# Extra bf16 products on TensorE between the units of three stages, and raw time steps in three PSUM banks instead of four

## The chip, the cores and the metric

The kernel runs on one core of a Trainium2 chip. The metric is the device time of one execution in microseconds (us), as the median of several runs.
## The reference, cut to what matters

Input: 16 sequences of 256 tokens with 128 features in float32, so 4096 tokens, or 32 tiles of 128. Two layers:

```python
# layer 0
x = x + mamba2(rmsnorm(x))          # dt = softplus(rmsnorm(x) @ dt_w + dt_bias), 4 heads
...                                 # token memory, gate
x = layernorm(x)
x = x + experts(layernorm(x) * ln_w + ln_b)     # router: 8 experts, the best 1, and a shared expert
# layer 1
x = layernorm(x + attention(x))     # 16 heads
x = layernorm(x + experts(x))       # router: 8 experts, the best 2, and a shared expert
```

None of the added products takes part in the result: nothing reads their output.

## The kernel before, in words

The program is a row of stages, each a block of five engine programs written out by hand. Semaphores order the engines within a block. Blocks end with a branch on each engine, and between some of them `released` places a barrier of all engines.

**prepare** (lines 92 to 331). The 32 tiles of tokens are eight units of four tiles. ScalarE squares a quarter of the input, VectorE (DVE) sums and scales it into `XN4` (`scaled(u)`), with GpSimd's power in between. TensorE's `turned(u)` transposes the four tiles of a unit into one of four banks of PSUM (line 291), ScalarE's `kept(u)` copies them to `XNT`, and TensorE's `dt_raw(u)` multiplies them by four columns of weights (line 300), the raw time steps, into a small part of a bank. VectorE's `dt_copied(u)` fetches those from PSUM (line 175). TensorE works one unit ahead: `turned(u + 1)` stands before `dt_raw(u)`. VectorE's program has in between: the conversion of the identity to bf16 (`IDB`, line 191), the selector `SEL` (line 197, 8192 columns), and the scaling of weights. After the last unit VectorE and ScalarE compute softplus and TensorE the running sums (lines 313 to 330). Then comes the barrier, and the stage **mamba** begins (its first products are on line 742).

**ffn_tokens** (lines 896 to 983, called once in each layer; called the token stage here). Again eight units of four tiles: TensorE transposes (line 979), ScalarE copies to `XNT` (line 961), TensorE multiplies by the router's eight columns (`logits(u)`, line 969), here one unit behind. VectorE copies the logits of half the tokens at a time to `LOG` (line 954). In layer 0 VectorE first computes the tokens of a unit, `XF` (lines 944 and 949), and TensorE waits for them; in layer 1 the tokens are there already, and TensorE starts after the barrier.

**experts** follows at once: VectorE picks the experts from `LOG`, TensorE works on the shared expert (lines 1341 and 1349) and counts (lines 1356 and 1357), and VectorE's positions `POS` let GpSimd scatter the rows.

A transpose of this kind is one matmul record in the trace, a float32 product two.

Of the kernel before, what the change touches and what calls it, by code (L numbers as in the profile page):

```python
# [12 lines left out]
P = 128  # L13
B, T, D = 16, 256, 128
NT = B * T // P
TT = T // P
EPS = 1e-5
MH, MP = 4, 64
# [4 lines left out]
TURNS = B // SLOTS  # L23
# [60 lines left out]
    engine.nop(nofuse=True)  # L84

def spread(ap, n):

    return ap.unsqueeze(2).broadcast_to((ap.shape[0], ap.shape[1], n))

def prepare(nc, sb, ps, sem, dram, k):

    SLOT4, QUARTERS, Q = 4, 4, NT // 4
    XN4 = sb("XN4", [P, SLOT4, 4, D])
    SQ = sb("SQ", [P, SLOTS, Q, D])
    MS = sb("MS", [P, NT])
# [7 lines left out]
    IDB = k.IDB  # L105
    psb = ps[:].bitcast(BF16)

    s_id, s_few = sem("ident_loaded"), sem("few_weights_loaded")
    s_c, s_wa, s_f = sem("const_loaded"), sem("wa_loaded"), sem("router_loaded")
    s_x = [sem(f"x_loaded{q}") for q in range(QUARTERS)]  # L110
    s_pow, s_zt = sem("power_set"), sem("zero_tile")
    s_sq, s_ms, s_rs, s_xn, s_tr, s_ev, s_dt, s_dtc = (sem(n) for n in (
        "squares", "mean_square", "rstd", "xn", "xn_transposed", "xn_kept", "dt_raw", "dt_copied"))
    s_mk, s_mkc, s_prod, s_w = sem("mk"), sem("mk_copied"), sem("products"), sem("weights_scaled")
# [11 lines left out]
        return ps[:, 512 * (u % SLOT4) + a:512 * (u % SLOT4) + z]  # L126

    def dt_bank(u, t=0, n=4):
        at = 512 * (SLOT4 + u % SLOT4) + MH * t
        return ps[:, at:at + MH * n]  # L130

    with nc.Block() as block:
# [25 lines left out]
        def _(dve):  # L158
# [14 lines left out]
            def dt_copied(u):  # L173
                dve.wait_ge(s_dt, u + 1)
                nc.vector.tensor_copy(DTR[:, 4 * u:4 * u + 4, :], dt_bank(u).rearrange("p (t h) -> p t h", h=MH)
                                      ).then_inc(s_dtc, 1)

            mean_square(0)
            mean_square(1)
            scaled(0)  # L180
# [6 lines left out]
                scaled(u)  # L187
            dt_copied(0)
            dve.wait_ge(s_c, 16)
            dve.wait_ge(s_id, 16)  # L190
            nc.vector.tensor_copy(IDB[:], k.c("ident"))
            nc.vector.tensor_copy(k.LATER[:], k.c("later"))
            link(nc.vector.tensor_copy(k.TID[:], k.c("tid")))
            dve.wait_ge(s_zt, 1)
            nc.vector.tensor_copy(k.Z[:].bitcast(U32)[:, :, D], k.TID[:, NT:NT + TILES])
            dt_copied(1)
            nc.vector.tensor_copy(k.SEL[:], k.c("sel")[0:96].unsqueeze(2).broadcast_to((96, TURNS * MH, T)))
            for u in range(2, 4):
                dt_copied(u)
            dve.wait_ge(s_wa, 32)  # L200

# [82 lines left out]
        @block.tensor  # L284
        def _(pe):
            def turned(u):
                pe.wait_ge(s_xn, u + 1)
                if u >= SLOT4:
                    pe.wait_ge(s_ev, u - SLOT4 + 1)
                for t in range(4):  # L290
                    last = nc.tensor.transpose(turned_bank(u, P * t, P * t + P), XN4[:, u % SLOT4, t, :], k.c("ident"))
                last.then_inc(s_tr, 1)

            def dt_raw(u):
                pe.wait_ge(s_ev, u + 1)
                if u >= SLOT4:
                    pe.wait_ge(s_dtc, u - SLOT4 + 1)
                for t in range(4):
                    at = 512 * u + P * t
                    last = nc.tensor.matmul(dt_bank(u, t, 1), k.XNT[:, at:at + P], k.w("dtw"), start=True, stop=True)  # L300
                last.then_inc(s_dt, 1)

            pe.wait_ge(s_id, 16)
            turned(0)
            pe.wait_ge(s_few, 16)
            for u in range(UNITS):
                if u + 1 < UNITS:
                    turned(u + 1)
                dt_raw(u)

            pe.wait_ge(s_wa, 32)
            pe.wait_ge(s_ev, UNITS)
            nc.tensor.matmul(ps[0:64, 1024:1152], k.w("kwt")[0:64], k.w("summ")[0:64], start=True, stop=True)
            nc.tensor.matmul(ps[:, 1536:1664], k.w("vwt")[0:64], k.w("summ")[0:64], start=True,
                             stop=True).then_inc(s_mk, 1)
            pe.wait_ge(s_dtc, UNITS)
            pe.wait_ge(s_mkc, 1)

            nc.tensor.matmul(ps[:, 2048:2176], MK[:], k.w("qw")[0:64], start=True, stop=True)
            nc.tensor.matmul(ps[:, 2560:2688], k.w("summ")[0:64], k.w("vwt")[0:64], start=True, stop=True)  # L320
            nc.tensor.matmul(ps[:, 2688:2816], VWT[:], k.w("g2"), start=True, stop=True).then_inc(s_prod, 1)
            pe.wait_ge(s_spd, 3)
            pe.wait_ge(s_c, 16)
            nc.tensor.matmul(ps[:, 0:64], k.c("tri"), LA2[:, 0], start=True, stop=True)
            nc.tensor.matmul(ps[:, 64:128], k.c("tri"), LA2[:, 1], start=True, stop=False)
            nc.tensor.matmul(ps[:, 64:128], k.c("ones"), LA2[:, 0], start=False, stop=True).then_inc(s_cum, 1)
            pe.wait_ge(s_parts, 1)
            for h2 in range(SLOTS):
                for t in range(TT):
                    last = nc.tensor.transpose(psb[0:96, h2 * 1024 + t * P:h2 * 1024 + t * P + P],  # L330
                                               SPLIT[:, t * SLOTS + h2], IDB[:])
            last.then_inc(s_cumt, 1)

# [565 lines left out]
def ffn_tokens(nc, sb, ps, sem, k, layer):  # L901

    norm = layer == 0
    X = k.X
    router = k.cf("router0" if norm else "router1")
    BANKS = 4
    VAR = sb("VAR", [P, NT])
    XW = sb("XW", [P, SLOTS, 4, D])
    s_var, s_rstd, s_link = sem("variance"), sem("rstd"), sem("links")
    s_xw, s_xf, s_tr, s_kept, s_lg = (sem(n) for n in (  # L910
        "tokens_weighted", "tokens", "turned", "turned_kept", "logits"))
    tokens = k.XF if norm else X

    def unit(t, u):
        return t[:, 4 * u:4 * u + 4, :]

    def tbank(u, a=0, z=512):
        return ps[:, u % BANKS * 512 + a:u % BANKS * 512 + z]

    def logit(n, z=1):  # L920
        at = 512 * (BANKS + n // (NT // 2)) + NE * (n % (NT // 2))
        return ps[:, at:at + NE * z]

    with nc.Block() as block:  # L924
        @block.gpsimd
        def _(pool):
            if norm:
                pool.wait_ge(s_var, 1)
                for g in range(NT // 8):
                    v = VAR[:, 8 * g:8 * g + 8]  # L930
                    nc.gpsimd.tensor_tensor(v, v, k.POWER[:, 0:8], ALU.pow).then_inc(s_rstd, 1)

        @block.vector
        def _(dve):
            if norm:
                link = Links(dve, s_link)
                link(nc.vector.tensor_tensor(VAR[:], k.RSTD[:], k.RSTD[:], ALU.mult))
                nc.vector.tensor_scalar(VAR[:], VAR[:], -EPS, 1.0 + EPS, ALU.mult, ALU.add).then_inc(s_var, 1)
                for u in range(UNITS):
                    dve.wait_ge(s_rstd, u // 2 + 1)  # L940
                    if u >= SLOTS:
                        dve.wait_ge(s_xf, u - SLOTS + 1)
                    for t in range(4):
                        last = nc.vector.scalar_tensor_tensor(
                            XW[:, u % SLOTS, t], X[:, 4 * u + t, :], VAR[:, 4 * u + t:4 * u + t + 1], k.cf("lnw"),
                            ALU.mult, ALU.mult)
                    last.then_inc(s_xw, 1)
                    dve.wait_ge(s_xw, u + 1)
                    nc.vector.tensor_tensor(unit(tokens, u), XW[:, u % SLOTS],
                                            k.cf("lnb").unsqueeze(1).broadcast_to((P, 4, D)), ALU.add).then_inc(s_xf, 1)  # L950
            for half in range(2):
                dve.wait_ge(s_lg, half + 1)
                at = NT // 2 * half
                nc.vector.tensor_copy(k.LOG[:, :, at:at + NT // 2],
                                      logit(at, NT // 2).rearrange("p (n e) -> p e n", e=NE))

        @block.scalar
        def _(act):
            for u in range(UNITS):
                act.wait_ge(s_tr, u + 1)  # L960
                nc.scalar.activation(k.XNT[:, 512 * u:512 * u + 512], tbank(u), ACT.Copy).then_inc(s_kept, 1)

        @block.tensor
        def _(pe):
            def logits(u):
                pe.wait_ge(s_kept, u + 1)
                for t in range(4):
                    n = 4 * u + t
                    last = nc.tensor.matmul(logit(n), k.XNT[:, P * n:P * n + P], router, start=True, stop=True)
                if u % (UNITS // 2) == UNITS // 2 - 1:  # L970
                    last.then_inc(s_lg, 1)

            for u in range(UNITS):
                if norm:
                    pe.wait_ge(s_xf, u + 1)
                if u >= BANKS:
                    pe.wait_ge(s_kept, u - BANKS + 1)
                for t in range(4):
                    last = nc.tensor.transpose(tbank(u, P * t, P * t + P), unit(tokens, u)[:, t, :], k.c("ident"))
                last.then_inc(s_tr, 1)  # L980
                if u:
                    logits(u - 1)
            logits(UNITS - 1)
# [1256 lines left out]
```

## Time and profile before

| what | value |
|---|---|
| median of 3 runs | 1065.31 us (1064.55 to 1069.82) |
| the profiled execution's own time | 1064.26 us |
| its span, first to last instruction | 1062.4 us |
| TensorE busy | 878.1 us, 83% of the span |
| VectorE busy | 714.3 us, 67% |
| ScalarE, GpSimd busy | 507.1 us (48%), 480.2 us (45%) |
| TensorE's mean granted clock | 0.900 |

### The profile page before, as it was taken

The numbers are of one execution on the slowest core, as the hardware profiler recorded it, in microseconds if no ns is written. First come the engines' busy times: TensorE is split into PE (matmuls) and PEld (weight loads), VectorE is DVE, ScalarE is ACT, GpSimd is POOL, SyncE is SP. The second block draws the span as 40 slices with busy tenths as digits, with TensorE's granted clock in tenths as the row PEclk, the third lists the DMA queues.
The fourth block names the chain that finished last, engine by engine and source line by source line (L and its number), as shares of the span: only waits on it lengthen the run. The fifth ranks groups of instructions, "written<-read, shape, count | busy, mean of one in ns | idle before, by whom it ended". The sixth has DMA issues, their size and how long they took to land. (4 is left out here: it accounts for less than half of the span.)

```text
span 1062.4 us, 25235 instructions
## 1 busy us (share of the span) xinstructions
PE 878.1 (83%) x8753; PEld 718.8 (68%) x8753; DVE 714.3 (67%) x1936; ACT 507.1 (48%) x1055; POOL 480.2 (45%) x668
## 2 busy tenths in 40 slices
PE   6699999999986988991668888888886987999940
PEld 5578788888864878991445555555554877999940
DVE  6478889888974664565587777777751356566546
ACT  3344554445531212662636666666664211666524
POOL 4020122112221156564574666676521077777763
PEclk9999999999985589996778999999998688999975
DMA  8420000000000012323672233223100012333515
GB/s 304 175 126 1 0 0 0 0 0 0 0 0 1 13 35 60 91 77 94 161 128 45 48 58 58 50 52 63 34 4 1 0 49 73 96 99 100 172 49 155
DMA packets 65130, 65.75 MB, mean 62 GB/s; under 512 B 12448, under 2 KB 57632, under 8 KB 63984
## 3 DMA queue, kind: packets, MB, share of 16 engines
q1 hardware_dynamic: 52080, 44.13, 15.8%
q0 software_dynamic: 12960, 20.37, 7.2%
q8 instruction: 61, 1.00, 0.4%
q14 instruction: 29, 0.24, 0.1%
HBM read 27.41 MB, written 24.03 MB: 48 GB/s over the span
## 5 line engine op out<-in xcount | busy, mean ns | idle before, releaser
L1762 DVE TENSOR_REDUCE attention_MXA<-ps 128x4 f32<-128x1024 f32 x128 | 154.9, 1223 | 47.4 <-PE ps L1914 47.1
L1829 ACT ACTIVATE XNT<-ps 128x512 f32<-128x512 f32 x256 | 140.6, 596 | 77.6 <-PE ps L1917 76.3
L1109 POOL DMA_INDIRECT by_token<-experts_ZS,experts_ID x117 | 113.0, 965 | 51.9 <-DVE experts_ZS L1243 33.0
L1103 POOL DMA_INDIRECT sorted<-experts_ZS,POS x96 | 94.4, 984 | 91.2 <-DVE POS L1181 62.5
L1381 PE MATMUL ps<-experts_XGT,experts_WC 128*128 128x128 f32 x936 | 125.2, 278 | 0.2 <-DVE experts_XGT L1230 0.2
L1593 POOL DMA_DIRECT2D ROWS<-QK x192 | 108.1, 566 | 35.0 <-issue 10.2
L1381 PEld LDWEIGHTS ps<-experts_XGT,experts_WC 128*128 128x128 f32 x936 | 115.3, 194 | 0.5 <-DVE experts_XGT L1230 0.5
L1905 PE MATMUL ps<-ROWS 50*128 50x256 bf16 x512 | 105.3, 286 | 12.3 <-DMA ROWS<-QK 8.6
L1909 PE MATMUL ps<-ROWS 53*128 53x256 bf16 x512 | 101.3, 276 | 0.7 <-ACT XNT L1829 0.5
L1914 PE MATMUL ps<-SI,DL 64*128 64x64 bf16 x1024 | 97.4, 195 | 0.0
L1917 PE MATMUL ps<-SI,DL 64*128 64x64 bf16 x1024 | 93.7, 190 | 0.0
L1914 PEld LDWEIGHTS ps<-SI,DL 64*128 64x128 bf16 x1024 | 86.2, 99 | 5.6
L451 POOL TENSOR_TENSOR mamba_YSQ<-mamba_YSQ 128x256 f32<-128x256 f32 x16 | 11.8, 734 | 164.6 <-ACT mamba_YSQ L679 164.6
L1917 PEld LDWEIGHTS ps<-SI,DL 64*128 64x128 bf16 x1024 | 83.2, 96 | 3.2
L1943 PE MATMUL ps<-XNT,attention_VSA 128*9 128x256 f32 x1024 | 68.3, 385 | 18.2 <-DVE attention_YAA L1770 16.9
L1905 PEld LDWEIGHTS ps<-ROWS 50*128 50x128 bf16 x512 | 47.6, 95 | 48.4 <-issue 17.3
L1316 ACT ACTIVATE experts_SG<-ps 128x256 f32<-128x256 f32 x117 | 44.8, 383 | 67.5 <-PE ps L1381 65.8
L1243 DVE COPY experts_ZS<-ps 128x128 f32<-128x128 f32 x117 | 34.2, 292 | 62.2 <-PE ps L1389 59.7
L1310 ACT ACTIVATE experts_WC<-W 128x512 f32 x117 | 72.3, 622 | 5.0 <-issue 4.5
L1389 PE MATMUL ps<-WD,experts_HG 128*128 x468 | 71.3, 276 | 1.1 <-DVE experts_HG L1235 1.1
L1341 PE MATMUL ps<-XNT,W 128*128 128x256 f32 x256 | 70.6, 426 | 1.3 <-PEq L924 1.3
L1389 PEld LDWEIGHTS ps<-WD,experts_HG 128*128 128x128 f32 x468 | 61.5, 192 | 1.5 <-issue 1.5
(295 smaller groups left out, 2190.1 us busy)
## 6 DMA issues: line engine op xcount, KB each, us to landing
sorted<-Z SPq DMA_DIRECT2D x3, 2580.0 KB, 13.5
experts_XG<-sorted SPq DMA_DIRECT2D x117, 64.5 KB
ROWS<-QK SPq DMA_DIRECT2D x192, 32.0 KB
ROWS<-QK POOLq DMA_DIRECT2D x192, 32.0 KB, 8.2
W<-w SPq DMA_DIRECT2D x2, 2304.0 KB, 15.6
experts_ZS<-by_token SPq DMA_DIRECT2D x6, 512.0 KB, 5.5
WD<-wd SPq DMA_DIRECT2D x2, 1152.0 KB, 19.8
X<-x SPq DMA_DIRECT2D x4, 512.0 KB, 5.6
```

Of the source, the lines that this page charges most:

```text
L1103: nc.gpsimd.indirect_dma_start(out=xs[c], out_offset=bass.IndirectOffsetOnAxis(ap=k.POS[:, c, n:n + 1], axis=0), in_=ZS[c][:, n], in_offse ...
L1109: nc.gpsimd.indirect_dma_start(out=ys[c], out_offset=bass.IndirectOffsetOnAxis(ap=ID[:, g:g + 1], axis=0), in_=OG[:, g % RING, 0:D], in_of ...
L1310: nc.scalar.activation(WC[:, g % KEPT_W], W1[:, bass.ds(one, 1), :].rearrange("p a f -> p (a f)"), ACT.Copy).then_inc(s_wc, 1)
L1381: last = nc.tensor.matmul(bank(p, i * P, i * P + P), WC[:, g % KEPT_W, i * P:i * P + P], XGT[:, p], start=True, stop=True)
L1389: last = nc.tensor.matmul(bank(p, 2 * P, 3 * P), HG[:, p, f * P:f * P + P], WD[:, bass.ds(one, 1), f].rearrange("p a f -> p (a f)"), start ...
L1593: engine.dma_start(k.RW[r:r + AD, i, p, :, at], k.QK[64 * hh:64 * hh + 64, i, PAIRS[c][i], cols]).then_inc(s, 16)
L1762: nc.vector.tensor_reduce(MX[:, p].rearrange("p t (b a) -> p b t a", b=2)[:, :, :, m], ps[:, 1024 * (m % 2):1024 * (m % 2) + 1024].rearran ...
L1829: nc.scalar.activation(PR[:, h // 4 % 2, other % 4], bank(1, h), ACT.Exp, scale=BASE[other % 2]).then_inc(s_ex, 1)
L1905: nc.tensor.matmul(o1, k.RW[r1, 0, p1, i1 // 2, x1 * T + t * P:x1 * T + t * P + P], k.RW[r1, 1, p1, i1 // 2, x1 * T:x1 * T + T], start=Tru ...
L1909: nc.tensor.matmul(o2, k.RW[r2, 1, p2, h2 // 2, x2 * T + t * P:x2 * T + t * P + P], k.RW[r2, 0, p2, h2 // 2, x2 * T:x2 * T + T], start=Tru ...
L1914: last1 = nc.tensor.matmul(o1[:, at:at + HROWS], k.DL[d1, 0, m], k.SI[d1, i1 // 2], start=False, stop=(m == 1))
L1917: last2 = nc.tensor.matmul(o2[:, at:at + HROWS], k.DL[d2, 1, m], k.SI[d2, h2 // 2], start=False, stop=(m == 1))
```

## The change

A helper `idle_products(nc, k, out, times)` issues products of the bf16 identity with itself, repeated over 512 columns, into the last bank of PSUM. They stand at these places on TensorE: 8 at the start of prepare, behind a new wait for the bf16 identity; 2 in each of its eight units, before `dt_raw`; 4, 4 and 8 at three places of its end; 12 at the start of the token stage of layer 1 (none in layer 0); and 2 in each unit of both token stages, behind the transposes. The last bank must be free for that, so the raw time steps of prepare rotate over three banks, and `dt_raw(u)` waits for the copy of unit u - 3 where it waited for u - 4. On VectorE the conversion of the identity moves to the start of prepare, and `SEL` is made in two halves, with a copy of raw time steps behind each.

```diff
+def idle_products(nc, k, out, times):
+
+    for _ in range(times):
+        nc.tensor.matmul(out, k.IDB[:], k.IDB[:].unsqueeze(1).broadcast_to((P, out.shape[-1] // P, P)),
+                         start=True, stop=True)
...
     def dt_bank(u, t=0, n=4):
-        at = 512 * (SLOT4 + u % SLOT4) + MH * t
+        at = 512 * (SLOT4 + u % SLOT3) + MH * t
         return ps[:, at:at + MH * n]
...
+            dve.wait_ge(s_id, 16)
+            nc.vector.tensor_copy(IDB[:], k.c("ident")).then_inc(s_idb, 1)
             mean_square(0)
             mean_square(1)
             scaled(0)
...
             dt_copied(0)
             dve.wait_ge(s_c, 16)
-            dve.wait_ge(s_id, 16)
-            nc.vector.tensor_copy(IDB[:], k.c("ident"))
             nc.vector.tensor_copy(k.LATER[:], k.c("later"))
...
             dt_copied(1)
-            nc.vector.tensor_copy(k.SEL[:], k.c("sel")[0:96].unsqueeze(2).broadcast_to((96, TURNS * MH, T)))
             for u in range(2, 4):
+                half = slice(TURNS * MH // 2 * (u - 2), TURNS * MH // 2 * (u - 1))
+                nc.vector.tensor_copy(k.SEL[:, half], k.c("sel")[0:96, half].unsqueeze(2).broadcast_to((96, TURNS * MH // 2, T)))
                 dt_copied(u)
...
             def dt_raw(u):
                 pe.wait_ge(s_ev, u + 1)
-                if u >= SLOT4:
-                    pe.wait_ge(s_dtc, u - SLOT4 + 1)
+                if u >= SLOT3:
+                    pe.wait_ge(s_dtc, u - SLOT3 + 1)
...
+            spare = ps[:, 3584:4096]
             pe.wait_ge(s_id, 16)
+            pe.wait_ge(s_idb, 1)
+            idle_products(nc, k, spare, 8)
             turned(0)
             pe.wait_ge(s_few, 16)
             for u in range(UNITS):
                 if u + 1 < UNITS:
                     turned(u + 1)
+                idle_products(nc, k, spare, 2)
                 dt_raw(u)
...
+            if not norm:
+                idle_products(nc, k, ps[:, 3584:4096], 12)
             for u in range(UNITS):
...
                 last.then_inc(s_tr, 1)
+                idle_products(nc, k, ps[:, 3584:4096], 2)
                 if u:
                     logits(u - 1)
```

On TensorE, at the start of prepare, before the change (`prepare_XN` is the scaled input, `W` weights):

```order
L291 MATMUL ps<-C,prepare_XN 128x128 x8
L300 MATMUL ps<-W,XNT 128x4 x4
L291 MATMUL ps<-C,prepare_XN 128x128 x4
L300 MATMUL ps<-W,XNT 128x4 x4
L291 MATMUL ps<-C,prepare_XN 128x128 x4
```

The same place after the change:

```order
L90 MATMUL ps<-IDB 128x512 x8
L299 MATMUL ps<-C,prepare_XN 128x128 x8
L90 MATMUL ps<-IDB 128x512 x2
L308 MATMUL ps<-W,XNT 128x4 x4
L299 MATMUL ps<-C,prepare_XN 128x128 x4
L90 MATMUL ps<-IDB 128x512 x2
L308 MATMUL ps<-W,XNT 128x4 x4
```

Eight products stand ahead of the first transposes, and two in each unit between the transposes and the four-column products.

TensorE at the end of prepare, after the change, from the last product of weights to the end of the block:

```order
L333 MATMUL ps<-W,prepare_VWT 128x128
L90 MATMUL ps<-IDB 128x512 x4
L337 MATMUL ps<-prepare_LA,C 128x64
L338 MATMUL ps<-prepare_LA,C 128x64
L339 MATMUL ps<-prepare_LA,C 128x64
L90 MATMUL ps<-IDB 128x512 x4
L344 MATMUL ps<-IDB,prepare_SPLIT 96x128 x4
L90 MATMUL ps<-IDB 128x512 x8
L139 UNCONDITIONAL_BRANCH
```

Before, the same rows stood there (L321, L324 to L326, L330) without those of L90; the last eight now stand between the last transposes and the barrier.

TensorE at the start of the token stage of layer 1, after the change (`X` the tokens, `F` the router's weights):

```order
L978 UNCONDITIONAL_BRANCH
L90 MATMUL ps<-IDB 128x512 x12
L996 MATMUL ps<-C,X 128x128 x4
L90 MATMUL ps<-IDB 128x512 x2
L996 MATMUL ps<-C,X 128x128 x4
L90 MATMUL ps<-IDB 128x512 x2
L984 MATMUL ps<-F,XNT 128x8 x4
```

In layer 0 the rows are the same but for the first twelve products, which it does not have.

## Rows read from the trace of the kernel before

**Rows 1.** The page: span, and granted clock in 40 slices, in tenths.
```profile
span 1062.4 us, 25235 instructions
PEclk9999999999985589996778999999998688999975
```

**Rows 2.** Busy time in chosen stretches (with clock, DMA share, GB/s).
```profile
10.50:30.70 20.20, 20.18 (x97) 19.76 (x97) 14.60 (x32) 6.54 (x10) 5.39 (x3) 1.00 0.67 280
346.00:366.90 20.90, 20.17 (x96) 19.67 (x96) 12.40 (x37) 4.78 (x8) 3.28 (x2) 0.50 0.00 0
818.00:838.00 20.00, 19.93 (x96) 19.73 (x96) 0.29 (x1) 4.78 (x8) 0.00 (x0) 0.50 0.00 1
547.00:564.00 17.00, 12.96 (x146) 9.50 (x146) 13.20 (x12) 1.66 (x2) 13.86 (x28) 0.50 0.39 69
367.50:373.00 5.50, 5.48 (x13) 4.38 (x14) 4.00 (x9) 2.11 (x3) 0.00 (x0) 0.50 0.24 63
373.00:377.00 4.00, 4.00 (x23) 3.63 (x23) 3.60 (x13) 0.60 (x1) 0.00 (x0) 0.99 0.00 0
```

**Rows 3.** Lines 291, 979 and 761, transposes: duration least/median/most, ns.
```profile
L291 PE MATMUL ps<-C,prepare_XN x32: 418/421/455, 10.5 to 27.1; 128*128 128x128 f32 x32
L979 PE MATMUL ps<-C,XF x32: 420/421/477, 346.1 to 363.3; 128*128 128x128 f32 x32
L761 PE MATMUL ps<-C,mamba_XS x64: 272/273/330, 57.0 to 289.7; 128*128 128x128 f32 x64
```

**Rows 4.** TensorE's timeline, prepare to mamba's start: start, us, what, [idle before].
```profile
10.51 1.94 PE L291 MATMUL ps<-C,prepare_XN 128*128 128x128 f32 x8 [10.51 <-DVE prepare_XN L170]
...
15.08 1.71 PE L300 MATMUL ps<-W,XNT 128*128 128x4 f32 x8
...
16.64 1.09 PE L291 MATMUL ps<-C,prepare_XN 128*128 128x128 f32 x4
...
17.53 1.71 PE L300 MATMUL ps<-W,XNT 128*128 128x4 f32 x8
...
35.94 0.69 PE L324 MATMUL ps<-prepare_LA,C 128*128 128x64 f32 x2 [1.27 <-DVE prepare_LA L236]
...
39.31 0.66 PE L330 MATMUL ps<-IDB,prepare_SPLIT 128*96 128x128 bf16 x4 [1.82 <-DVE prepare_SPLIT L244]
...
44.52 2.05 PE L742 MATMUL ps<-XNT,W 128*128 128x256 f32 x4 [4.55 <-DVEq L898]
```

**Rows 5.** TensorE's timeline in attention, 256-column bf16 products at clock 0.50.
```profile
794.96 0.39 PE L1909 MATMUL ps<-ROWS 53*128 53x256 bf16 x1
795.15 0.31 PE L1917 MATMUL ps<-SI,DL 64*128 64x64 bf16 x2
```

**Rows 6.** Timelines of VectorE and GpSimd, prepare to mamba's start.
```profile
25.79 0.16 DVE L175 COPY prepare_DTR<-ps 128x16 f32<-128x16 f32 x1
...
30.79 0.17 DVE L175 COPY prepare_DTR<-ps 128x16 f32<-128x16 f32 x1 [1.53 <-PE ps L300]
...
40.61 0.28 DVE L253 TENSOR_SCALAR NCUMT<-ps 96x256 bf16<-96x256 bf16 x1
...
41.99 0.96 POOL L445 MEMSET mamba_CB<- 128x1036 f32 x1 [25.05 <-POOLq L2031]
```

**Rows 7.** VectorE's timeline, end of layer 0's token stage.
```profile
357.75 0.69 DVE L949 TENSOR_TENSOR XF<-ffn_tokens_XW,F 128x512 f32<-128x512 f32 x1
...
366.93 0.29 DVE L954 COPY LOG<-ps 128x128 f32<-128x128 f32 x1 [8.29 <-PE ps L969]
```

**Rows 8.** Layer 1's token stage: TensorE's timeline, then waits behind it (us, times, longest).
```profile
818.07 1.94 PE L979 MATMUL ps<-C,X 128*128 128x128 f32 x8 [4.63 <-PEq L2031]
...
838.77 3.75 PE L1341 MATMUL ps<-XNT,W 128*128 128x256 f32 x8 [0.63 <-PEq L924]
...
DVE experts_HS L1196 <- ACT experts_SS L1300: 0.9, 1, 0.9
...
DVE experts_CI L1162 <- PE ps L1357: 0.4, 1, 0.4
```

More of the change, by code:

```diff
@@ L92, in prepare @@
 def prepare(nc, sb, ps, sem, dram, k):
-    SLOT4, QUARTERS, Q = 4, 4, NT // 4
+    SLOT4, SLOT3, QUARTERS, Q = 4, 3, 4, NT // 4
     XN4 = sb("XN4", [P, SLOT4, 4, D])
@@ L110, in prepare @@
     s_x = [sem(f"x_loaded{q}") for q in range(QUARTERS)]
-    s_pow, s_zt = sem("power_set"), sem("zero_tile")
+    s_idb, s_pow, s_zt = sem("ident_cast"), sem("power_set"), sem("zero_tile")
     s_sq, s_ms, s_rs, s_xn, s_tr, s_ev, s_dt, s_dtc = (sem(n) for n in (
@@ L321, in _ @@
             nc.tensor.matmul(ps[:, 2688:2816], VWT[:], k.w("g2"), start=True, stop=True).then_inc(s_prod, 1)
+            idle_products(nc, k, spare, 4)
             pe.wait_ge(s_spd, 3)
@@ L326, in _ @@
             nc.tensor.matmul(ps[:, 64:128], k.c("ones"), LA2[:, 0], start=False, stop=True).then_inc(s_cum, 1)
+            idle_products(nc, k, spare, 4)
             pe.wait_ge(s_parts, 1)
@@ L332, in _ @@
             last.then_inc(s_cumt, 1)
+            idle_products(nc, k, spare, 8)
 def ordered(text):
```

## The prediction

> **What bounds the kernel now.** I read the page first. TensorE is busy 83% of the span, and its granted clock is not high throughout: after the mamba stage and before the end there are slices of 5 and 6 tenths [rows 1]. The change adds products on TensorE at places where their result is not used, so all depends on what they do to that clock and on whether TensorE sets the end of those stages. So I looked next at stretches with their clock. In both token stages TensorE is busy 20.17 of 20.90 us and 19.93 of 20.00 us, all at 0.50, that is 1.2 GHz [rows 2]. The prepare stage is just as full, 20.18 of 20.20 us, and the column shows 1.00 [rows 2]; but no change of level is on record before 48.8 us, so the column says nothing there. The durations do: a transpose takes 421 ns in prepare, 421 ns in the token stage at 0.50, and 273 ns on line 761 in mamba, at 1.00 [rows 3]. Prepare ran at 1.2 GHz as well. In all three stages TensorE sets the end: VectorE's last copy of raw time steps comes at 30.79 after a wait of 1.53 us for it, VectorE's last copy of logits in layer 0 at 366.93 after 8.29 us [rows 6, 7], and in layer 1 nothing else works at all.
>
> One unit of eight, at the low level: from 15.08 to 17.53, so 2.45 us, of which the four transposes are 17.53 - 16.64 = 0.89 and the four small products 1.56 [rows 4]. The units of the token stages are alike (19.93 / 8 is 2.5).
>
> **What one added product costs.** No product of 512 bf16 columns stands in the trace. The nearest are those of 256 columns in attention: at 0.50 the next record starts 0.19 to 0.21 us later (795.15 - 794.96) [rows 5]. Twice that is 0.38 to 0.43 us; I take 0.43, which is 512 columns at 1.2 GHz, and half, 0.21, at the high level. Two per unit are 0.86 us low and 0.43 high. At the high level the rest of a unit halves: 0.45 + 0.78, and with two products 1.66 us. So the change **loses 0.86 us a unit if the level stays low, and gains 0.79 us a unit if it is high**. The lower bound of an added product is nothing, where TensorE would wait anyway.
>
> **Will the clock rise, and hold?** What stands before rises and what doesn't: 367.50 to 373.00 was work almost only of 256-column float32 products back to back, and behind it, at 373, the clock is 0.99 [rows 2]. That took 5.5 us. Layer 1 repeats it: eight records of line 1341 take 3.75 us, low, at 838.77 [rows 8]. On the other side, transposes and products of four or eight columns never raised it in 20 us, twice [rows 2]. The mixture that comes nearest to the changed units is the start of attention: 547 to 564, products of 256 and 64 columns with waits between, over half the rows of the array, busy 12.96 of 17.00 us, all at 0.50 [rows 2]. In a changed unit at the low level the long products are 0.86 of 3.31 us, the rest being what never raised it. From that I take the side of "stays low" where the units begin low, which is prepare and layer 0. In layer 1 twelve products stand back to back, 5.1 us at the low level, a run like the one before the rise at 373: there I expect the rise. Once high, a unit is 1.66 us with the same products in it, twice as dense, and I expect it to hold to the stage's end.
>
> A rule speaks against the first half of this. The Trainium skill, "TensorE: Matmul & The Clock Gate", section "Why this matters for your kernels", says to keep TensorE busy continuously to get the full rate. The rows show an engine busy 20.17 of 20.90 us at half rate, so busy records alone don't do it; what would follow if these units did is the first rival.
>
> **Prepare, step by step.** The bf16 identity is converted before VectorE's first work, where it waits for its input anyway: nothing. The first eight products, 8 x 0.43 = 3.4 us, fall into TensorE's wait of 10.51 us [rows 4] and are hidden as long as the identity lands by 7; they stand back to back and may raise the level for a short while, for which I credit 1.0 us. The eight units: 8 x 0.86 = 6.9. The copy that stood at 30.79 then comes 5.9 later. Three banks for four: a wait on an earlier copy would bind only if TensorE came sooner than before, and it comes later; the two halves of `SEL` and the copies among them end well before the last units. Nothing. Four products before line 324: TensorE waits 1.27 us there [rows 4], they take 1.7 low or 0.9 high, so 0.4 or 0; four before line 330, wait 1.82 [rows 4], hidden. Together +0.2. Eight behind line 330: before, VectorE's last work began at 40.61 and the barrier let go at 41.99, 1.1 us after its end at 40.89 [rows 6]. The transposes start at 39.31 [rows 4]; the eight behind them end 3.4 later low (43.3) or 1.7 later high (41.6), so the barrier slips 2.4 or 0.7. Sixteen products within some 8 us, with nothing but longer products between, look like a rise: I take 0.7. What they may give back is mamba's start: its first four records take 2.05 us [rows 4], twice their time at the high level, and the level rose at 48.8, 4.3 us after 44.52, so at most 2.1 us; 4.5 us lie between the last transposes and it, so I credit 1.0. Prepare: 5.9 + 0.2 + 0.7 - 1.0 = **+5.8 us**.
>
> **Layer 0, token stage.** No products ahead. In the first unit TensorE waits for VectorE's tokens, so the two products of that unit hide; seven units: 7 x 0.86 = **+6.0 us** on the copy at 366.93. VectorE has the last tokens ready at 357.75 + 0.69 = 358.4 [rows 7], so it isn't the bound.
>
> **Layer 1, token stage.** The engine starts at 818.07, released by the barrier [rows 8], so the twelve products are all on the path: 5.1 us if low to the end, 3.4 if the first four are low and the rest high; I take 4.5. The units: 8 x 1.66 = 13.3 in place of 8 x 2.45 = 19.6: -6.3. So -1.8 on the logits. Behind it, if the level is still high, the first products of the experts (3.75 us now) take 1.9, and VectorE's waits of 0.9 for ScalarE behind them and 0.4 for line 1357 go [rows 8]: -1.3. Layer 1: **-3.1 us**.
>
> **The sum:** 5.8 + 6.0 - 3.1 = +8.7 us. The profiled execution took 1064.26 us, its span being 1062.4, and the median of the runs is 1.05 above it. 1064.3 + 8.7 = **1073.0 us**. A difference under 0.5% (5.3 us) can hardly be told from no change here, so this is slower, by 0.8%.
>
> **The rivals.**
> A. The level rises and holds in all three stages. Prepare: units of 1.66 us outrun VectorE, and with three banks the last raw product waits for the fifth copy, which stands behind `SEL` and the scaled weights at 25.79 [rows 6]; 0.8 and a copy later it is 26.8, so -4.0, and with the tail's 0.7 and 2.1 at mamba's start -5.4. Layer 0: behind the last tokens at 358.4 come transposes 0.45, ScalarE 0.6, and the small products of two units, say 361.4, -5.5, and -1.3 in the experts as above: -6.8. Layer 1 -3.1. Together -15.3: 1049 us. For it speaks that units at the high level would hold themselves; against it that they must first get there. It decides at one point: whether the level is high when the second unit begins.
> B. It rises in layer 0 but not for good in prepare. The first two units there have four products and eight transposes and no small products yet, the densest 3.5 us of that stage. 5.8 - 6.8 - 3.1 = -4.1: 1060 us.
> C. It holds in prepare, through the first eight products, but not in layer 0: -5.4 + 6.0 - 3.1 = -2.5: 1062 us.
> D. It rises nowhere, the units of layer 1 included: prepare 6.9 + 0.4 + 2.4 = 9.7, layer 0 6.0, layer 1 5.1 + 6.9 = 12.0: 1092 us. Against it are the rows behind 367.5.
> E. The products cost nothing visible and do nothing: 1064. Only hidden work could do that, and TensorE has no idle time in the units.
>
> **How the numbers follow.** The forecast has 0.52, B 0.18, A 0.12, C 0.07, D 0.06, E 0.05. Where the level changes can differ from run to run, so medians may fall between B and the forecast. The forecast's own range is 1068 to 1077: the first eight products may credit 0 to 3 us in prepare, the barrier may slip 0.7 to 2.4, mamba's start give 0 to 2.1. The range over all, leaving out A and D (0.18), is 1058 to 1078. Faster by over 0.5% (under 1060.0): A and half of B, 0.21. Within: half of B, C, E and a tenth of the forecast's, 0.26. Slower: 0.53.
>
> **What the profile after would show.** Transposes of 421 ns in prepare (right) or 273 (A, C); the last copy of raw time steps near 36.7 (or 27); the low level over the whole token stage of layer 0, with its last logits some 6 us later behind the stage's start, against one of the high level and some 5.5 earlier; in layer 1 a rise within 6 us of the stage's start, holding, and 17.8 us from start to last logits. The prediction is wrong if two 512-column products in a unit are enough to raise the level from below, which no row of before shows.

## The result, and the profile after

The forecast was slower, 1073.0 us. Measured was not slower: the median of twelve runs is 1060.50 us (1051.58 to 1075.56), against 1064.65 us (1062.08 to 1069.82) for twelve runs of the kernel before on the same chip. The ratio after to before is 0.9931 [0.9913, 0.995]. This ratio leaves out, as disturbed, every run over 1.5% above the fastest of its kernel, which here drops four runs of the changed kernel (1069.4, 1070.5, 1071.2 and 1075.6) that turn out to be its own doing; the ratio of the two medians over all twelve is 0.9961. With all twelve kept, the two means are 1062.5 and 1064.8 us, 2.3 us apart with a standard error of 2.3: a gain of the change as a whole is not clear of its own spread, while the forecast's +8.7 us is ruled out.

The twelve runs are not spread evenly. They stand in three groups of four: 1051.6, 1054.3, 1056.0, 1056.8; then 1060.3, 1060.4, 1060.6, 1063.0; then the four at 1069 to 1076. Before, the spread was 8 us; now it is 24. The profiled execution took 1054.28 us (span 1052.5, mean clock 0.913), one of the first group. All positions below are from it.

Its page, span and granted clock:

```profile
span 1052.5 us, 25404 instructions
PEclk9899999999985889995967999999998999999965
```

Beside [rows 1], the dips of the two token stages are shallower. The level is on record from 13.6 us on here, so prepare can be read by its clock as well. Chosen stretches of the profile after, columns as in [rows 2]: prepare from the rise on, layer 0's token stage in two pieces, layer 1's in two:

```profile
13.60:26.40 12.80, 12.17 (x98) 10.67 (x99) 10.87 (x27) 4.22 (x7) 2.50 (x2) 1.00 0.79 335
341.30:344.70 3.40, 3.35 (x12) 2.24 (x13) 3.33 (x10) 1.02 (x2) 3.27 (x2) 0.50 0.00 0
344.70:356.90 12.20, 12.20 (x101) 11.16 (x100) 9.05 (x27) 3.75 (x7) 0.00 (x0) 1.00 0.01 2
811.60:815.70 4.10, 4.05 (x10) 1.46 (x11) 0.00 (x0) 0.00 (x0) 0.00 (x0) 0.50 0.01 4
815.70:830.10 14.40, 14.39 (x115) 12.73 (x113) 0.29 (x1) 4.78 (x8) 0.00 (x0) 1.00 0.00 1
```

In all three stages the level starts low, rises once and holds to the end of the units. Lines 299 and 996 are the transposes (291 and 979 in [rows 3]), duration least/median/most in ns:

```profile
L299 PE MATMUL ps<-C,prepare_XN x32: 272/273/477, 10.1 to 22.9; 128*128 128x128 f32 x32
L996 PE MATMUL ps<-C,XF x32: 272/273/474, 341.3 to 354.5; 128*128 128x128 f32 x32
L996 PE MATMUL ps<-C,X x32: 272/273/308, 816.2 to 827.7; 128*128 128x128 f32 x32
```

The median fell from 421 to 273 ns in each stage, so most units ran at 2.4 GHz. (In prepare the rise at 13.6 us came in the first unit; the eight products ahead and the first eight transposes were slow.) TensorE's timeline after, in prepare, at mamba's start and in both token stages (line 90 is the added product):

```profile
5.48 3.57 PE L90 MATMUL ps<-IDB 128*128 128x512 bf16 x8 [5.48 <-DVE IDB L186]
10.10 1.97 PE L299 MATMUL ps<-C,prepare_XN 128*128 128x128 f32 x8 [1.05 <-DVE prepare_XN L177]
11.86 1.06 PE L90 MATMUL ps<-IDB 128*128 128x512 bf16 x2
...
16.13 0.59 PE L90 MATMUL ps<-IDB 128*128 128x512 bf16 x2
16.56 0.95 PE L308 MATMUL ps<-W,XNT 128*128 128x4 f32 x8
17.37 0.64 PE L299 MATMUL ps<-C,prepare_XN 128*128 128x128 f32 x4
...
40.05 1.23 PE L757 MATMUL ps<-XNT,W 128*128 128x256 f32 x4 [3.38 <-DVEq L913]
...
341.35 1.11 PE L996 MATMUL ps<-C,XF 128*128 128x128 f32 x4 [9.50 <-DVE XF L964]
342.25 1.06 PE L90 MATMUL ps<-IDB 128*128 128x512 bf16 x2
...
811.65 4.75 PE L90 MATMUL ps<-IDB 128*128 128x512 bf16 x12 [4.63 <-PEq L2049]
816.23 0.60 PE L996 MATMUL ps<-C,X 128*128 128x128 f32 x4
```

An added product at the high level costs 0.21 us (16.56 - 16.13, halved), and at the low level 0.43, as taken. A unit at the high level is 1.7 us. VectorE's copies that end the three stages, and its positions behind layer 1:

```profile
26.51 0.18 DVE L182 COPY prepare_DTR<-ps 128x16 f32<-128x16 f32 x1 [1.05 <-PE ps L308]
...
353.03 0.69 DVE L964 TENSOR_TENSOR XF<-ffn_tokens_XW,F 128x512 f32<-128x512 f32 x1
...
356.94 0.29 DVE L969 COPY LOG<-ps 128x128 f32<-128x128 f32 x1 [3.02 <-PE ps L984]
...
830.13 0.29 DVE L969 COPY LOG<-ps 128x128 f32<-128x128 f32 x1 [5.74 <-PE ps L984]
...
840.04 0.18 DVE L1199 CAST POS<-experts_POS 128x32 uint32<-128x32 f32 x1
```

**Where 9.9 us of the span went**, as differences between these positions, before and after:

| stretch | before | after | difference |
|---|---|---|---|
| to mamba's first product | 44.52 | 40.05 | -4.47 |
| mamba, to layer 0's first transpose | 301.54 | 301.30 | -0.24 |
| layer 0: first transpose to last logits | 20.87 | 15.59 | -5.28 |
| layer 0: last logits to positions | 11.39 | 10.48 | -0.91 |
| experts and attention, to layer 1's token stage | 439.75 | 444.23 | +4.48 |
| layer 1: stage's start to last logits | 20.11 | 18.48 | -1.63 |
| layer 1: last logits to positions | 11.40 | 9.91 | -1.49 |
| rest | | | -0.35 |

The line with the plus sign holds no changed instruction. It comes back in the last section.

### The profile page after: what moved, and what is told of

The parts are those of the page before. It is cut to its first block and busy times, and to the rows that moved or that the text cites. A ratio compares the mean times of both kernels' runs of the same rounds, so it can differ in the third digit from the quotient of the medians.

```text
span 1052.5 us, 25404 instructions
## 1 busy us (share of the span) xinstructions
PE 870.1 (83%) x8837; PEld 698.4 (66%) x8837; DVE 714.1 (68%) x1937; ACT 507.4 (48%) x1055; POOL 479.8 (46%) x668
## 5 line engine op out<-in xcount | busy, mean ns | idle before, releaser
L1932 PE MATMUL ps<-SI,DL 64*128 64x64 bf16 x1024 | 98.4, 196 | 0.0
L1935 PE MATMUL ps<-SI,DL 64*128 64x64 bf16 x1024 | 95.2, 192 | 0.0
L1359 PE MATMUL ps<-XNT,W 128*128 128x256 f32 x256 | 65.1, 401 | 1.3 <-PEq L939 1.3
## 6 DMA issues: line engine op xcount, KB each, us to landing
WD<-wd SPq DMA_DIRECT2D x2, 1152.0 KB, 19.4
```

The lines of the kernel that those rows point to most:

```text
L1359: last = nc.tensor.matmul(stage(u, T * i, T * i + T), W1[:, NE, i * P:i * P + P], k.XNT[:, T * u:T * u + T], start=True, stop=True)
L1932: last1 = nc.tensor.matmul(o1[:, at:at + HROWS], k.DL[d1, 0, m], k.SI[d1, i1 // 2], start=False, stop=(m == 1))
L1935: last2 = nc.tensor.matmul(o2[:, at:at + HROWS], k.DL[d2, 1, m], k.SI[d2, h2 // 2], start=False, stop=(m == 1))
```

## The experiments

Three theories were tried against each other. **S**: in prepare and layer 0 the level of the whole stage is decided in its first two units, and differs from one execution to the next; once high it holds, and from below it does not rise in the units behind them. **R**: the rate of products in the steady units raises the level from below, sooner or later. A third: the clock is not the cause, but the three banks and the new order of VectorE. All runs below were compared with the kernel before on the same chip. Three chips were used (experiments 1 to 4, 5 to 8, 9 to 12), on which the kernel before has medians of 1064.59, 1065.14 and 1064.75 us, so medians of different groups can be set side by side to about 1 us. One execution of each kernel is profiled. The edits are relative to the changed kernel.

### 1. No added products, all else as changed

```diff
-            idle_products(nc, k, spare, 8)
...
-                idle_products(nc, k, spare, 2)
...
-                idle_products(nc, k, ps[:, 3584:4096], 2)
```

(and every other call).

> The change without any added product: three banks for the raw time steps, the identity converted first, SEL in two halves. Both theories: nothing is left that touches the clock, and TensorE comes no sooner to a bank than before, so within 1 us of the kernel before in every execution, with no wide spread. If the three banks or VectorE's order cost or give something, this is where it shows.

Measured: 1064.26 us (1062.9 to 1066.48), ratio 1.0001 [0.9992, 1.0011]. At the low level the banks, the two halves of `SEL` and the earlier identity are worth nothing, so the third theory falls. Gain and spread both need the products.

### 2 to 4. The three stages, one at a time

Experiment 2 keeps the products of prepare alone, 3 those of layer 0 alone, 4 those of layer 1 alone:

```diff
 # 3: all calls in prepare and the twelve ahead taken out, and in a unit
-                idle_products(nc, k, ps[:, 3584:4096], 2)
+                idle_products(nc, k, ps[:, 3584:4096], 2 if norm else 0)
```

> The products of prepare alone; both token stages as before. Theory S (the start decides): the level rises in the first microseconds of the units in some executions and then holds, in others it does not rise, so executions fall into groups, about 5 us faster than before and about 6 us slower, with few between. Rival R (the rate decides): two products in each unit raise the level from below in any execution, so all executions are 4 to 5 us faster and lie close together. The profiled one should show transposes of 273 ns in most of prepare if its time is low, of 421 ns if it is high.

> Two products in each unit of layer 0's token stage, nothing else. Theory S: two groups, about 6.8 us faster than before (logits some 15.6 us behind the stage's first transpose) and 6.0 us slower (27 us behind it). Rival R: all executions about 6 us faster. In either case the 24 us between these two times of S cannot come from memory traffic, since the stage has none.

> Twelve products ahead and two in each unit of layer 1's token stage, nothing else. Both theories: the twelve stand back to back and raise the level every time, so every execution is 2 to 3.5 us faster than before, without a second group; the twelve take 4.0 to 5.1 us, depending on when the level rises among them.

| | median, us (runs) | range | ratio |
|---|---|---|---|
| 2, prepare | 1068.79 (12) | 1059.45 to 1073.2 | 1.0026 [0.9999, 1.0053] |
| 3, layer 0 | 1061.88 (12) | 1058.32 to 1072.81 | 0.9976 [0.9951, 1.0] |
| 4, layer 1 | 1063.68 (11) | 1060.8 to 1066.5 | 0.9992 [0.9981, 1.0004] |

Layer 0 alone splits in two: nine runs at 1058.3 to 1062.7, three at 1068.6 to 1072.8. (The 24 us in its expectation is a slip: 27 - 15.6 is 11.4.) Its fast group, median 1061.3, is only 3.3 us below the kernel before, where 6.8 were expected; none of the nine was profiled. Prepare alone is spread over 14 us, eight of its twelve runs above 1067 us, and not in two clean groups as S expected. Layer 1, whose twelve products stand directly ahead of its units, is one group, but gained 0.9 us where 2 to 3.5 were expected. Prepare has a run ahead too, eight products, with a wait of 1.05 us between them and the units in the profile after, and that did not keep it from splitting. The profiled execution of experiment 3 was one of the upper group (1068.56 us). Its layer 0 stage, first the stretch, then the transposes (line 990 here), then one unit and the last logits:

```profile
345.20:372.00 26.80, 26.78 (x112) 22.92 (x112) 12.41 (x36) 4.78 (x8) 3.20 (x2) 0.50 0.00 1
```

```profile
L990 PE MATMUL ps<-C,XF x32: 421/421/474, 345.2 to 367.5; 128*128 128x128 f32 x32
```

```profile
350.29 1.09 PE L990 MATMUL ps<-C,XF 128*128 128x128 f32 x4
351.17 1.06 PE L90 MATMUL ps<-IDB 128*128 128x512 bf16 x2
352.03 1.71 PE L979 MATMUL ps<-F,XNT 128*128 128x8 f32 x8
...
372.02 0.29 DVE L964 COPY LOG<-ps 128x128 f32<-128x128 f32 x1 [11.34 <-PE ps L979]
```

TensorE is busy 26.78 of 26.80 us with two products in each unit, and the level doesn't rise: this is what the forecast described, and 26.83 us from first transpose to last logits is +5.96 on 20.87. It speaks against R. The Trainium skill, "TensorE: Matmul & The Clock Gate", section "Why this matters for your kernels", wants TensorE kept busy continuously to reach the full rate; this stretch, with TensorE busy in all but 0.02 us of the records, stayed at half rate throughout, and the measurement decides.

The profile of experiment 2 (1064.0 us of span) caught a third way. The two stretches of its prepare stage, and what stands between them:

```profile
9.10:19.40 10.30, 8.07 (x61) 6.52 (x61) 9.24 (x20) 5.28 (x7) 6.27 (x4) 1.00 1.05 419
19.40:31.50 12.10, 12.10 (x54) 10.45 (x53) 6.57 (x16) 2.16 (x4) 0.00 (x0) 0.50 0.36 151
```

```profile
18.50 1.05 PE L308 MATMUL ps<-W,XNT 128*128 128x4 f32 x8 [0.60 <-DVE prepare_DTR L182]
19.41 1.09 PE L299 MATMUL ps<-C,prepare_XN 128*128 128x128 f32 x4
```

The level was high from 9.1 on, the fast units then ran into the wait for the three banks (0.60 us), and at 19.4 the level fell and never came back, though TensorE is busy 12.10 of 12.10 us behind it. In the profile after the like wait came only at 25.44 us (0.63 us), when the stage was all but over. So a rise that comes early can be lost again in mid-stage, which S did not allow for, and in this profile the level didn't return within the stage. Whether the wait for a bank lost it was not tested.

Four profiled executions have the very same instructions in prepare: in the one after the level rose at 13.6 and held, in experiment 2 it rose at 9.1 and was lost, and in experiments 5 and 8, further down, it was low up to the last copy.

### 5 to 7. A run of products where TensorE waits anyway

```diff
 # 5: nine ahead of layer 0's units, behind the barrier, where TensorE waits for XF
-            if not norm:
-                idle_products(nc, k, ps[:, 3584:4096], 12)
+            idle_products(nc, k, ps[:, 3584:4096], 9 if norm else 12)
 # 6: prepare with ten ahead and three in a unit
-            idle_products(nc, k, spare, 8)
+            idle_products(nc, k, spare, 10)
...
-                idle_products(nc, k, spare, 2)
+                idle_products(nc, k, spare, 3)
 # 7: both
```

> The changed kernel with nine products more, ahead of the units of layer 0's token stage, where TensorE waits for VectorE's first tokens for some 4 us after the barrier, so they cost nothing. Theory S (the start decides): the level rises there in every execution; the group in which layer 0 is low, some 13 us slower, is gone. Prepare still splits. Median 3 to 6 us faster than the changed kernel's 1060.5, so about 1055. Rival R (the products in the units decide): no difference, or a little slower.

> The changed kernel with ten products ahead and three (for two) in each unit of prepare. Theory S: a denser start and denser units let the level rise and hold in prepare in most executions, about 5 us better than a low prepare with two and no worse than 0.2 us a unit against a high one, because VectorE's copies set the pace there; layer 0 still splits by some 12 us. If the level stays low in spite of it, three products cost 2.5 us a unit more in place of 1.7: over 5 us slower than the changed kernel.

> Both: ten products ahead and three in each unit of prepare, nine ahead of layer 0's units. Theory S: all three stages run high in nearly every execution, so one narrow group near the changed kernel's fastest, 1050 to 1054, 1% below the kernel before, with no execution over 1060. Rival R: as wide as the changed kernel.

| | median, us (runs) | range | ratio |
|---|---|---|---|
| 5, ahead of layer 0 | 1060.32 (11) | 1051.81 to 1067.63 | 0.994 [0.9918, 0.9962] |
| 6, more in prepare | 1056.17 (10) | 1051.6 to 1065.86 | 0.9932 [0.99, 0.9964] |
| 7, both | 1052.08 (5) | 1049.17 to 1055.92 | 0.987 [0.9847, 0.9892] |

Experiment 5 missed its expected median (1055), but no run is over 1068 any more, and its profile shows that layer 0 is what changed: TensorE's timeline there, and VectorE's copies that end prepare and layer 0:

```profile
346.49 3.46 PE L90 MATMUL ps<-IDB 128*128 128x512 bf16 x9 [5.42 <-PEq L2048]
350.56 0.66 PE L995 MATMUL ps<-C,XF 128*128 128x128 f32 x4 [0.62 <-DVE XF L964]
```

```profile
37.03 0.17 DVE L182 COPY prepare_DTR<-ps 128x16 f32<-128x16 f32 x1 [2.20 <-PE ps L308]
...
365.80 0.29 DVE L969 COPY LOG<-ps 128x128 f32<-128x128 f32 x1 [2.66 <-PE ps L984]
```

In one and the same execution prepare stayed low (last copy 37.03, 6.2 us later than before) and layer 0 was high from its first transposes on (0.66 us for four, last logits 15.24 us behind them). The two stages are decided apart. Experiment 6 leaves two groups, seven runs at 1051.6 to 1056.8 and three at 1064.7 to 1065.9. Experiment 7 leaves one, 7 us wide, at the place of the fastest group; it has five runs only, but experiments 10 and 11 below, which contain the same two edits but for layer 1's run and prepare's end, add twelve, and none of these seventeen is above 1056 us. Experiment 6 changed two things at once, ten products ahead for eight and three in a unit for two, so which of them helps prepare is not shown. (Its expectation has a slip: a third product costs 0.43 us a unit more at the low level, about 3.4 us over the stage.)

### 8. Layer 0's first two units without products

The test between S and R: the six steady units keep theirs.

```diff
-                idle_products(nc, k, ps[:, 3584:4096], 2)
+                idle_products(nc, k, ps[:, 3584:4096], 0 if norm and u < 2 else 2)
```

> The changed kernel without the products in the first two units of layer 0's token stage; units three to eight keep two each. Theory S: these six units start low and never rise, so layer 0 costs 5 us more than before in every execution, no execution is under 1058, and the median is about 1067. Rival R: the level rises from the third unit on, and the stage loses only a few tenths to the changed kernel's fast case: median 1056 to 1060.

Measured: 1071.49 us (1064.06 to 1076.92), ratio 1.0048 [1.0024, 1.0071], where the changed kernel has 1060.50. Its layer 0:

```profile
352.60:378.50 25.90, 25.24 (x108) 22.22 (x108) 12.42 (x36) 4.78 (x8) 3.21 (x2) 0.50 0.00 1
```

Low from end to end, 25.97 us to the last logits. Four products of 0.43 us taken out of the head, and the median is 11.0 us higher, 4.5 us above what S expected; prepare is low too in the profiled execution, the slowest of the twelve (last copy of raw time steps at 37.19). R falls.

One thing makes this profile a fair partner of the one after. Between mamba and layer 0's units the level falls once more, in the one after 6.9 us ahead of the first transpose (334.4), in experiment 6, whose layer 0 is the same and rose as well, 7.0, and in experiment 8 again 6.9 (345.7): the same timing, and without the four products no rise. In experiment 3, which has the four products and did not rise, that fall came 4.8 us ahead. So the timing may be what decides in an execution, but with one profile of each this is a hint and no more.

### 9. Products only ahead, none in the units

```diff
-                idle_products(nc, k, spare, 2)
...
-                idle_products(nc, k, ps[:, 3584:4096], 2)
```

(with experiment 5's nine ahead of layer 0).

> Products only ahead of the units (8 in prepare, 9 in layer 0, 12 in layer 1, and those at prepare's end), none within units. If only the start counted, the level would hold through the units and this would be the fastest of all, near 1045, since a unit at the high level is then 1.23 us. If the products in the units are what holds it, the level falls within a few us of each start: prepare and layer 0 gain 0.5 to 2 us each against the kernel before, layer 1 loses 2 to 4 for the twelve on its path, and the total is 1062 to 1068.

Measured: 1064.09 us (1061.82 to 1066.75), ratio 0.9995 [0.9981, 1.0009]. Layer 0 in three pieces, with the run of nine in the first:

```profile
340.70:344.10 3.40, 2.87 (x7) 1.02 (x8) 1.09 (x5) 0.00 (x0) 2.38 (x2) 0.50 0.00 0
344.10:347.50 3.40, 1.72 (x11) 0.93 (x10) 3.33 (x11) 0.60 (x1) 3.40 (x3) 1.00 0.00 0
347.50:366.00 18.50, 18.25 (x91) 18.16 (x89) 10.40 (x31) 4.18 (x7) 1.02 (x1) 0.50 0.01 1
```

The run raises the level, and without products in the units it is gone again at 347.5, behind a stretch in which TensorE waited for `XF` and was busy 1.72 of 3.40 us, and stays away for 18.5 us. In experiment 5 the same waits stood there (0.62 and 0.69 us), the units had their products, and the level held. So in layer 0 the run raised the level and the products in the units kept it.

### 10 and 11. Layer 1's run earlier, and prepare's end without products

```diff
 # 10, on top of 7: the run stands at the end of attention's program, ahead of the barrier
+            idle_products(nc, k, ps[:, 3584:4096], 12)
...
-            idle_products(nc, k, ps[:, 3584:4096], 9 if norm else 12)
+            idle_products(nc, k, ps[:, 3584:4096], 9 if norm else 2)
 # 11, on top of 7: the calls of 4, 4 and 8 at prepare's end taken out
```

> The kernel with both run-ups, and ten of layer 1's twelve products moved from behind the barrier to the end of attention's program on TensorE, where it waits 4.6 us for the barrier (twelve there, two behind it). If what layer 1 gave was small because the twelve stood on the path (4.75 us in the changed kernel's profile), this gives 3 to 4 us more than its sibling with both run-ups: 1048 to 1049. If the level falls in the gap at the barrier, layer 1 splits, with executions 5 us slower than the sibling.

> The kernel with both run-ups, without the sixteen products at the end of prepare. By the prediction's terms they cost 0.9 us on the path (0.7 at the barrier, 0.2 before) and give back 1.0 at mamba's start: no difference over 1 us, 1051 to 1053.

Measured: 10 takes 1048.41 us in six runs (1046.75 to 1051.03), ratio 0.9844 [0.9821, 0.9866], the lowest median here, 3.7 us ahead of 7 where 3 to 4 were expected; the intervals of the two ratios just overlap, so the profile has to carry the difference. TensorE's timeline:

```profile
804.18 4.39 PE L90 MATMUL ps<-IDB 128*128 128x512 bf16 x12
...
809.90 0.59 PE L90 MATMUL ps<-IDB 128*128 128x512 bf16 x2 [1.34 <-PEq L2049]
810.33 0.60 PE L995 MATMUL ps<-C,X 128*128 128x128 f32 x4
```

The twelve are mostly in a wait for the barrier, where in the profile after they cost 4.58 us on the path. They are not quite free there: from the last product of attention's output to the release of the barrier it is 5.9 us here and 4.9 us in the profile after, so 1.0 us of the 4.7 that the stage itself gained on experiment 7 (14.33 us from its start to the last logits, against 19.05) is paid back, which leaves the 3.7. Experiment 11 takes 1053.57 us in six runs (1049.9 to 1055.48), ratio 0.9881 [0.9855, 0.9906]; its interval overlaps that of 7, so whether prepare's last sixteen products do anything stays open.

### 12. The same instructions, four columns wide

```diff
-        nc.tensor.matmul(out, k.IDB[:], k.IDB[:].unsqueeze(1).broadcast_to((P, out.shape[-1] // P, P)),
+        nc.tensor.matmul(out[:, 0:4], k.IDB[:], k.IDB[:, 0:4],
                          start=True, stop=True)
```

> The changed kernel with each added product cut from 512 columns to 4, so as many instructions and weight loads and next to no columns. Every theory here says that it is the columns that raise the level, so it stays low in all three stages as before, and nothing is gained; each product still takes some 0.1 us at the low level, so 1066 to 1072, in a narrow group. If it were as fast as the changed kernel, the reason would be something else than TensorE's work, such as the changed order.

Measured: 1070.16 us (1067.63 to 1071.52), ratio 1.0039 [1.0019, 1.0058]. Its layer 0, and one pair:

```profile
347.00:369.60 22.60, 21.86 (x112) 21.20 (x112) 12.54 (x37) 4.78 (x8) 3.33 (x2) 0.50 0.00 1
```

```profile
348.02 0.24 PE L90 MATMUL ps<-IDB 128*128 128x4 bf16 x2
```

The same number of added instructions, 0.12 us each, left the level low in this profile's three stages and costs its own time, 1.7 us in layer 0; none of the eight runs is under 1067.6 us. Only the width of the added products differs from the changed kernel, so neither their number nor their places alone bring what it gains.

## Why the prediction was wrong, step by step

**The failed step** is "From that I take the side of 'stays low' where the units begin low, which is prepare and layer 0." It took for one outcome what differs from one execution to the next: in some the level rises at the head of the stage and holds. The rows behind it were read for a steady unit, and for steady units it is true: in experiments 3 and 8 two products in a unit never raised the level from below, in 26.80 and 25.90 us. But a stage does not begin with steady units. In layer 0 the first two have four products and eight transposes and no small products, and behind exactly these the level rose in the profile after, at 344.7. In prepare the head is the eight products ahead, eight transposes and two products; the forecast let the eight raise the level "for a short while" and credited 1.0 us, and in experiment 2 the rise that they brought at 9.1 lasted 10.3 us, to the end of the fourth unit. What is special in layer 0's head stood in the text, under rival B alone, and was given 0.18. Taking the four products out of this head (experiment 8) left no rise in the profile and no run under 1064 us; with nine more ahead of it (5, 7, 10, 11) layer 0 was high from its first transposes in all four profiles. In prepare ten ahead and three in a unit did the same in the four profiles that have them (6, 7, 10, 11), and the two edits are not told apart. The Trainium skill, "TensorE: Matmul & The Clock Gate", section "What's actually happening", says that the moment of the change is not tied to the kernel's start and so varies between runs. The three groups, 24 us wide in one and the same kernel, are in line with it; what it is in an execution that settles the head one way was not isolated.

**The sizes of both branches** held in the units, and less well behind them:

| term | predicted | measured |
|---|---|---|
| layer 0, low | +6.0 | +5.96 (experiment 3) |
| layer 0, high, to last logits | -5.5 | -5.28 (after) |
| layer 0, high, experts' head | -1.3 | -0.91 (after) |
| prepare, low, last copy | 36.7 | 37.03 (experiment 5) |
| prepare, high, last copy | 26.8 | 26.51 (after) |
| prepare, last copy to mamba's first product | +0.9 | -0.19 (after), +0.38 (experiment 5) |
| layer 1, the twelve products | 4.5 | 4.58 (after) |
| layer 1, start to last logits | -1.8 | -1.63 (after) |
| layer 1, experts' head | -1.3 | -1.49 (after) |

So the forecast's case exists, in the four runs at 1069.4 to 1075.6 around its 1073.0; the middle group stands at the 1060 and 1062 of rivals B and C, the fastest 3 to 8 us above the 1049 of rival A. That the groups are these cases is inferred from their times and from the profiles of single executions, as only one execution of each kernel is profiled. A chance of 0.52 for one in three was the error, and since the median falls into the middle group the sign came out the other way; with groups of four, that it fell there is in part the luck of the twelve runs.

**Layer 1** went as forecast in its stage: a run back to back, a rise 4.1 us after its start, and the level held. (The 17.8 us from start to last logits do not agree with the -1.8 of the same text, as the units' 8 x 2.45 = 19.6 end half a us ahead of the last logits; -1.8 on 20.11 is 18.3, and 18.48 was measured. And "nothing else works at all" was too strong: ScalarE is busy 4.78 us there [rows 2], which changes nothing.) The total is another matter. Experiment 4 has -3.1 us from the stage's start to the positions in its profile, but the median is only 0.9 us below that of before, with an interval that reaches from -2.0 to +0.4. The next section has a candidate; the remainder is not settled.

**Prepare's end.** Of the 1.0 us credited at mamba's start little came: the level rose at 34.1, as the sixteen products were meant to bring about, but fell again at 40.9, 0.85 us behind mamba's first product, and was low up to 44.3. From mamba's first product to layer 0's first transpose 0.24 us were gained, less than that stretch differs among executions without products there (300.52 us in experiment 3, 301.90 in experiment 1). In experiment 10 the level rose at 36.1 and held, and the stretch took 299.46 us, 2.1 less than before: what the prediction allowed at most, in one execution. The slip of the barrier for which it charged 0.9 us in all came to -0.19 and +0.38 (table). **Three banks** cost nothing at the low level, as said; at the high level TensorE catches up with them, as rival A had it (a wait of 0.63 us at 25.44 in the profile after).

## What to carry to other kernels

The level that a stage's first units reach can be the level it keeps, so look at what TensorE does in the stage's first microseconds, apart from its steady loop, and time such a change in ten or more runs before believing one. Products whose result nobody reads pay in pairs: a run of full-width ones in a wait that is there anyway (before a barrier, before the first input), and a few in each unit to hold what it gained; here the runs alone were worth nothing (experiment 9), layer 0's units without a run were a gamble (experiment 3), and both together with the runs off the path were worth 1.6% [1.3%, 1.8%] (experiment 10). When a forecast hangs on one switch, price both sides and ask whether the switch may fall differently each time, as the chance then belongs to the median and not to the case.

## What the runs showed of the hardware beside this

**The level of an unchanged stage varies too, and 2 to 3 us of its length go with it.** Attention begins low, and where it rises differs. From its first product to the rise, after and then before:

```profile
538.80:563.10 24.30, 20.94 (x268) 14.86 (x270) 18.25 (x16) 6.14 (x10) 11.60 (x24) 0.50 0.31 54
```

```profile
547.80:567.60 19.80, 16.36 (x208) 12.35 (x210) 16.13 (x14) 4.05 (x6) 13.06 (x27) 0.50 0.36 65
```

That is 24.3 against 19.8 us. Over the fourteen profiles the length of attention follows the low time in it, all of it counted: with 22.4 to 24.2 us of low level in attention it takes 259.15 to 260.3 us (before and experiments 1, 2, 3 and 9), with 28.5 to 31.8 us it takes 261.5 to 262.8 (after and the other eight). That is 2.6 of the 4.48 us that the profile after gives back; 1.8 more stand ahead of attention, between the first product that makes its inputs and its own first, and there it is no matter of the clock but of the wait for the DMA that fills `ROWS`, before and then after:

```profile
547.85 0.39 PE L1905 MATMUL ps<-ROWS 50*128 50x256 bf16 x1 [8.62 <-DMA ROWS<-QK]
```

```profile
538.84 0.39 PE L1923 MATMUL ps<-ROWS 50*128 50x256 bf16 x1 [10.70 <-DMA ROWS<-QK]
```

All four kernels of experiments 5, 6, 7 and 10 are of the longer kind and so is experiment 4, whose missing 2 us it would explain. So is experiment 12, whose three stages stayed low as before, while experiment 9 is not, so a rise in those stages is not needed for it; one execution of each does not show whether something in these kernels pushes it there or chance does.
